# Windowed attention and dynamic depthwise convolution: group-norm statistics finished one row earlier, a reordered head, and output transposes written by image row

### What is the reference?

```python
def _gn(v, G=32, eps=1e-05):                      # group norm, 3 channels a group
    g = v.reshape(B_, G, C_ // G, H_, W_)
    m = jnp.mean(g, axis=(2, 3, 4), keepdims=True)
    s = jnp.var(g, axis=(2, 3, 4), keepdims=True)
    return ((g - m) / jnp.sqrt(s + eps)).reshape(v.shape)

# block 1: shifted-window attention (8x8 windows, shift 4, 6 heads of 16)
xw = windows(roll(_gn(x), -4))                    # 1024 windows x 64 tokens x 96
q, k, v = split(xw @ qkv_w.T + qkv_b)
attn = softmax(q * SCALE @ k.T + bias[rpb_table] + MASK)
x = x + roll(unwindow((attn @ v) @ proj_w.T + proj_b), +4)

# block 2: depthwise 7x7 convolution whose taps come from the pooled normalised image
g = _gn(x)
y = relu(batchnorm(g.mean(axis=(2, 3)) @ w1.T))
wdyn = (y @ w2.T + b2).reshape(b, c, 7, 7)
x = x + depthwise_conv(g, wdyn, pad=3) + bias
```

### What does the change do?

The statistics of the next image are taken six chunks a row instead of five, so that they are complete early in the last row but one. Their chain is split: sums and moments in half units 4 and 5 of that row, the group product and the variance in half unit 6, the square root in its last unit, the scale in the last row; its results are built in a tile of their own (`gnx`), and handed over by one copy.

In `head` the fifth half unit's scores move behind the hidden layer, and its maximum behind the padding of the columns. The two running sums are first reduced over 4 columns by one VectorE operation (`mom`), and `moments` multiplies 2 columns of it instead of 8; the square root and the mean's row of the second norm stand earlier on ScalarE, the steps of the variance are 3 instead of 5, and the long padding fills stand behind the short ones. `WARM_CONV` goes from 14 to 8.

The output transposes write each bank in the order of the image's rows (stride 32 in the bank), so that one evacuation moves 512 columns instead of two of 256 (in the first row block still two). The first image begins with an ordinary row instead of a `head`, with 24 filler products ahead of it and more fillers in its first two units.

```diff
-WARM_CONV = 14
+WARM_CONV = 8
+WARM_START = 24
 
 N_SETUP = 10
-N_GN = 14
-N_PREP = 19
+N_GN = 12
+N_PREP = 17
...
+            js = {(0, 0): [0], (1, 0): [1], (1, 1): [2], (2, 0): [3], (3, 0): [4], (3, 1): [5]}.get((k, h), [])
+            if isinstance(rr, int) and rr == ROWS // 2 - 1:
+                js = [j for j in js if odd == 0 and j < 2]
+            at = [6 * (odd - 1) + j for j in js]
+            return [(12 * rr + c, 6 * rr + c // 2, c % 2) for c in at]
...
-            src = ps_conv[m % 4][0:C, :].rearrange("c (i a w y) -> c i a y w", i=4, a=2, y=WS)
+            src = ps_conv[m % 4][0:C, :].rearrange("c (a y w) -> c a y w", a=2, y=WS)
+            if byh > 0:
+                dst = bass.AP(x1[:].tensor, (2 * byh + 1) * slot + BLK * quarter,
+                              [[BY * slot, C], [-3 * slot, 2], [W, WS], [1, BLK]])
+                return copy(dst, src)
             for par in range(2):
-                dst = stage(byh, par)[:, :, BLK * quarter:BLK * (quarter + 1)].rearrange("c y (i w) -> c i y w", w=WS)
-                last = copy(dst, src[:, :, par, :, :])
+                last = copy(stage(byh, par)[:, :, BLK * quarter:BLK * (quarter + 1)], src[:, par, :, :])
             return last
...
             def gn_sqrt(n):
                 act.wait_ge(s_gnvar, n + 1)
-                nc.scalar.activation(gst[:, 9:10], gst[:, 8:9], ACT.Sqrt).then_inc(s_gnsq, 1)
+                nc.scalar.activation(gnx[:, 9:10], gnx[:, 8:9], ACT.Sqrt).then_inc(s_gnsq, 1)
+
+            def gn_square(n):
+                act.wait_ge(s_bnst, CHUNKS * (n + 1))
+                means = bnst[:].rearrange("c n (h s) -> c s (n h)", h=2)[:, 1, :]
+                nc.scalar.activation(gch[:], means, ACT.Square).then_inc(s_gnsqd, 1)
...
-                if not start:
-                    square(b - 1, ROWS - 1, KU - 1)
                 evac_v(ua + 1, 1)
                 evac_q(ua + 3, 1)
-                exp(4, 2 * ua + 4)
+                moments_sqrt(b - 1)
                 evac_ot(ua, 0)
                 evac_pt(2 * ua + 2)
                 evac_k(ua + 3, 1)
-                if not start:
-                    moments_sqrt(b - 1)
+                mean_rows(b - 1)
...
             def gn_aggregate(b, link):
 
                 dve.wait_ge(s_bnst, CHUNKS * (b + 1))
+                both = bnst[:].rearrange("c n (h s) -> c s (n h)", h=2)[:, 1:3, :]
+                link(nc.vector.reduce_sum(gnx[:, 0:2], both, axis=AX.X))
+
+            def gn_moments(b, link):
                 half = CHUNK // 2
-                me, ve, mo, vo = bnst[:, :, 1], bnst[:, :, 2], bnst[:, :, 4], bnst[:, :, 5]
-                tt(gch[:, 0, :], me, mo, ALU.add)
-                tt(gch[:, 2, :], me, me, ALU.mult)
-                tt(gch[:, 3, :], mo, mo, ALU.mult)
-                link(tt(gch[:, 1, :], ve, vo, ALU.add))
-                link(tt(gch[:, 2, :], gch[:, 2, :], gch[:, 3, :], ALU.add))
-                link(stt(gch[:, 1, :], gch[:, 2, :], float(half), gch[:, 1, :], ALU.mult, ALU.add))
-                link(nc.vector.reduce_sum(gst[:, 0:2], gch[:, 0:2, :], axis=AX.X))
-                ts(gst[:, 12:13], gst[:, 0:1], half / (H * W), None, ALU.mult)
-                ts(gst[:, 13:14], gst[:, 1:2], 1.0 / (H * W), None, ALU.mult).then_inc(s_gnst, 1)
+                dve.wait_ge(s_gnsqd, b + 1)
+                link(nc.vector.reduce_sum(gnx[:, 2:3], gch[:], axis=AX.X))
+                link(ts(gnx[:, 3:4], gnx[:, 2:3], float(half), gnx[:, 1:2], ALU.mult, ALU.add))
+                ts(gnx[:, 12:13], gnx[:, 0:1], half / (H * W), None, ALU.mult)
+                ts(gnx[:, 13:14], gnx[:, 3:4], 1.0 / (H * W), None, ALU.mult).then_inc(s_gnst, 1)
 
             def group_variance(link, g, src, var_ready):
                 link(nc.vector.tensor_copy(g[:, 4:5], src[:, 0:1]))
-                link(nc.vector.tensor_copy(g[:, 6:7], src[:, 1:2]))
-                link(tt(g[:, 7:8], g[:, 4:5], g[:, 4:5], ALU.mult))
-                link(tt(g[:, 6:7], g[:, 6:7], g[:, 7:8], ALU.subtract))
-                ts(g[:, 8:9], g[:, 6:7], EPS, None, ALU.add).then_inc(var_ready, 1)
+                link(ts(g[:, 7:8], g[:, 4:5], g[:, 4:5], None, ALU.mult))
+                ts(g[:, 8:9], src[:, 1:2], g[:, 7:8], EPS, ALU.subtract, ALU.add).then_inc(var_ready, 1)
...
+            def gn_hand_over(b):
+
+                wait_past(dve, s_xn, UNITS * b)
+                nc.vector.tensor_copy(gst[:, 4:7], gnx[:, 4:7]).then_inc(s_gnok, 1)
...
+                        six = isinstance(r, int) and r == ROWS - 2
...
+                        if stats and six and i == 6:
+                            gn_variance(b + 1, gn_link[0])
                         if stats and final and i == 0:
-                            gn_aggregate(b + 1, gn_link[0])
+                            gn_scale(b + 1, gn_link[0])
                         if stats and final and i == 1:
-                            gn_finish(b + 1, gn_link[0])
+                            gn_hand_over(b + 1)
                         if left >= AHEAD - 1:
                             row_sum(i + AHEAD - 1, n + AHEAD - 1)
                             invert(i + AHEAD - 1, n + AHEAD - 1)
-                        if stats and final and i == 0:
-                            gn_variance(b + 1, gn_link[0])
-                        if stats and not final:
+                        if stats and six and i == 4:
+                            gn_aggregate(b + 1, gn_link[0])
+                        if stats and six and i == 5:
+                            gn_moments(b + 1, gn_link[0])
+                        if stats and not (isinstance(r, int) and r == 0):
                             for c, half, par in chunks_in(rr, odd, k, h):
...
-            def head(b, final_y):
+                    sums_reduced(b)
+
+            def head(b):
 
                 n = WG * b
                 add_bias(3, n + 3, False, 0)
                 row_max(3, n + 3)
                 row_sum(2, n + 2)
                 invert(2, n + 2)
-                if final_y:
-                    evac_y(b - 1, ROWS - 1, KU - 1)
-                add_bias(4, n + 4, False, 0)
+                evac_y(b - 1, ROWS - 1, KU - 1)
+                sums_reduced(b - 1)
                 row_sum(3, n + 3)
                 invert(3, n + 3)
-                row_max(4, n + 4)
+
+            def sums_reduced(b):
+                dve.wait_ge(s_acc, SUMS * (b + 1))
+                nc.vector.reduce_sum(mom[:].rearrange("p (i c) -> p i c", i=2), acc, axis=AX.X).then_inc(s_mom, 1)
...
+                if not final:
+                    next_group(b + 1, 4)
...
+                        if gn and i == 6:
+                            pe.wait_ge(s_ot, ua)
+                            gn_group(b + 1)
...
-                                pe.wait_ge(s_ot, ua)
-                                gn_group(b + 1)
-                                pe.wait_ge(s_gnvar, b + 2)
...
+                        if gn and i == 6:
+                            pe.wait_ge(s_gnvar, b + 2)
...
-            def head(b, start):
+            def head(b):
 
                 ua, n = UNITS * b, WG * b
                 transpose(0, n, 0)
                 pe.wait_ge(s_add, n + 3)
                 scores(1, n + 3, ua + 1, 1)
                 keys(ua + 2, 0, 2)
-                if not start:
-                    pe.wait_ge(s_v, ua + 1)
-                    project(ua - 1, KU - 1)
+                pe.wait_ge(s_v, ua + 1)
+                project(ua - 1, KU - 1)
                 attend(0, n, ua, 0)
                 transpose(1, n + 1, 0)
-                next_scores(b, 4)
-                if start:
-                    pe.wait_ge(s_v, 1)
-                else:
-                    pe.wait_ge(s_y, ua)
+                pe.wait_ge(s_y, ua)
                 val(ua + 1, 1)
-                if not start:
-                    pe.wait_ge(s_add, n + 5)
-                    moments(b - 1)
+                pe.wait_ge(s_add, n + 4)
+                moments(b - 1)
                 queries(ua + 3, 1, 3)
-                if not start:
-                    moments_square(b - 1)
+                moments_group(b - 1)
                 attend(1, n + 1, ua, 0)
                 transpose(2, n + 2, 0)
-                if not start:
-                    moments_group(b - 1)
+                mean_row(b - 1)
                 keys(ua + 3, 1, 3)
                 attend(0, n + 2, ua + 1, 1)
+                hidden(b - 1)
                 transpose(3, n + 3, 0)
-                if not start:
-                    mean_row(b - 1)
                 pe.wait_ge(s_v, ua + 2)
                 val(ua + 2, 2)
-                if not start:
-                    hidden(b - 1)
                 attend(1, n + 3, ua + 1, 1)
+                pe.wait_ge(s_mrow, b)
+                pe.wait_ge(s_ex, b)
+                next_scores(b, 4)
...
-                pe.wait_ge(s_acc, SUMS * (b + 1))
                 pe.wait_ge(s_y, UNITS * (b + 1))
-                total = ps_s[0:C, 0, 0:1]
```

(114 more changed lines are left out.)

68 lines of the change are left out of this document (27 added, 41 removed).

### What does the profiler show before the change?

How to read it: one execution, slowest core, us unless ns; L and a number is a source line. 1 busy time by engine, 2 the same in 40 slices (tenths; PEclk the granted TensorE clock), 3 DMA queues, 4 the chain that set the end, 5 groups by cost and what they waited for, 6 DMA issues and landing times.

```text
span 1664.4 us, 55293 instructions
## 1 busy us (share of the span) xinstructions
PE 1519.8 (91%) x22846; PEld 1102.2 (66%) x22846; DVE 1139.6 (68%) x1881; ACT 1201.8 (72%) x2012; POOL 1016.1 (61%) x829
## 2 busy tenths in 40 slices
PE   0689999989989999989988999998999999999896
PEld 0367777756667777767566777776757777777655
DVE  4558888875557888875554788886565677777444
ACT  0568898876368888877445889896745888989424
POOL 1368888863118888867013888885610888888400
PEclk9989999998999999988896999997899999999898
DMA  9103322212662223311454223221155311111065
GB/s 229 34 11 89 87 63 67 63 41 58 135 186 61 68 68 87 87 45 33 85 132 137 62 69 95 77 63 45 33 110 168 95 40 39 39 46 45 21 138 174
DMA packets 95198, 134.24 MB, mean 81 GB/s; under 512 B 18808, under 2 KB 68184, under 8 KB 94168
## 3 DMA queue, kind: packets, MB, share of 16 engines
q1 hardware_dynamic: 87656, 126.85, 30.0%
q10 hardware_dynamic: 7408, 5.61, 1.5%
HBM read 78.02 MB, written 27.70 MB: 64 GB/s over the span
## 4 chain that ended last, share of the span: by engine, by line
PE 61%; POOL 10%; DVE 8%; issue 6%; ACT 5%; DMA 4%; ACTq 3%; SPq 3%; POOLq 0%; DVEq 0%
PE ps_t L1057 9%; PE ps_s L1044 7%; PE ps_qk L1027 6%; PE ps_o L1070 6%; PE ps_vy L1078 5%; PE ps_vy L1077 5%; PE ps_qk L1023 5%; PE ps_vy L1033 5%; POOL area L388 4%; PE ps_t L1235 3%; SPq L263 2%; DVE area L802 2%; ACTq L665 2%; PE ps_qk L1235 2%; DVE mx L807 2%
## 5 line engine op out<-in xcount | busy, mean ns | idle before, releaser
L388 POOL TENSOR_TENSOR area<-area,mx 128x768 f32<-128x768 f32 x256 | 376.7, 1472 | 313.0 <-DVE mx L807 312.0
L393 POOL TENSOR_TENSOR area<-area,rc 128x768 f32<-128x768 f32 x256 | 376.6, 1471 | 139.3 <-DVE rc L815 139.3
L802 DVE TENSOR_TENSOR area<-ps_s,bias 128x768 f32<-128x768 f32 x256 | 245.0, 957 | 251.5 <-PE ps_s L1044 250.6
L510 ACT ACTIVATE area<-area 128x768 f32<-128x768 f32 x256 | 214.8, 839 | 86.4 <-POOL area L388 84.0
L807 DVE TENSOR_REDUCE mx<-area 128x12 f32<-128x768 f32 x256 | 243.7, 952 | 8.7
L811 DVE TENSOR_REDUCE sm<-area 128x12 f32<-128x768 f32 x256 | 241.4, 943 | 7.7 <-ACT area L510 7.4
L1057 PE MATMUL ps_t<-idn,area 128*128 128x128 f32 x1536 | 235.3, 292 | 11.9 <-issue 5.2
L514 ACT ACTIVATE area<-ps_t 128x768 f32<-128x768 f32 x256 | 203.7, 796 | 30.3 <-PE ps_t L1057 30.1
L1070 PEld LDWEIGHTS ps_o<-area,v 128*32 128x32 f32 x6144 | 130.3, 113 | 133.3 <-issue 86.3
L1077 PEld LDWEIGHTS ps_vy<-wp,area 96*128 96x128 f32 x1024 | 169.6, 197 | 65.8 <-issue 64.9
L1078 PE MATMUL ps_vy<-dg,xn 96*128 96x96 f32 x1024 | 202.9, 281 | 0.0
(11 more groups left out here) (145 smaller groups left out, 2068.0 us busy)
## 6 DMA issues: line engine op xcount, KB each, us to landing
x<-x SPq DMA_DIRECT2D x64, 408.0 KB, 5.2
out<-x SPq DMA_DIRECT2D x60, 384.0 KB, 4.7
slab<-in_x SPq DMA_DIRECT2D x32, 576.0 KB, 7.0
chunk<-in_x SPq DMA_DIRECT2D x96, 192.0 KB, 2.4
area<-toep SPq DMA_DIRECT2D x96, 128.0 KB, 3.5
slab<-toep SPq DMA_DIRECT2D x80, 128.0 KB, 3.2
slab<-in_x SPq DMA_DIRECT2D x32, 192.0 KB, 6.5
x<-in_x SPq DMA_DIRECT2D x4, 768.0 KB, 16.7
```

The lines of the kernel that those rows point to most:

```text
L388: nc.gpsimd.tensor_tensor(s[i % 4], s[i % 4], mx[i % 4][:].unsqueeze(2).broadcast_to([P, GH, N]), ALU.subtract).then_inc(s_sub, 1)
L393: nc.gpsimd.tensor_tensor(s[i % 4], s[i % 4], rc[i % 4][:].unsqueeze(2).broadcast_to([P, GH, N]), ALU.mult).then_inc(s_p, 1)
L802: tt(s[i % 4].rearrange("p (e j a) k -> p e j (a k)", e=2, a=2), ps_s[:, :, 0:2 * P].rearrange("p j (e n) -> p e j n", e=2), term, ALU.add ...
```

### How long did it take before?

| what | value |
|---|---|
| time, median of 3 runs | 1667.57 us (1662.45 to 1667.6) |
| the profiled execution | 1666.26 us, span 1664.4 us |
| granted TensorE clock, mean | 0.956 of full speed |
| TensorE matmul busy | 1519.8 us (91%) |
| ScalarE busy | 1201.8 us (72%) |
| VectorE busy | 1139.6 us (68%) |
| GpSimd busy | 1016.1 us (61%) |
| chain that ended last, by engine | PE 61%, POOL 10%, DVE 8%, ACT 5%, DMA 4% |

### Did it help?

The edit saved 4.4% of the run time.

| kernel | time, median | span of the profiled execution | mean granted clock |
|---|---|---|---|
| before | 1665.01 us (1659.41 to 1667.6, 4 runs) | 1664.4 us | 0.956 |
| after | 1591.21 us (1587.84 to 1594.22, 4 runs) | 1590.8 us | 0.962 |

A forecast was written before the change was run, and what follows sets the result against it. TensorE was taken to set the pace, with gains where it stands still or runs at lower clock. Terms of 17, 20, 3 and perhaps 1 us summed to 41; 36 were kept, giving 1631 us, range 1610 to 1654 us.

The forecast's parts named there:

- a sum of 41: All predicted gains together, 41 us; 36 us kept, since an extra chunk in each row and newly formed waits give some back.
- The norm chain: Last row: TensorE's waits and low clock lose 5.7 us an image; spread over two rows, 17 us gained for three.
- Head and taps: First moment product to first convolution product: a shorter chain saves 6 to 7 us an image, 20 us for three.
- The fewer fillers: Ahead of the convolution: fewer filler products matter only if the taps arrive earlier, which was predicted; no size of its own.
- The last image: Head and taps of the last image: predicted to gain 3 us.
- The start: Start of the first image: predicted to give perhaps 1 us.
- Behind the convolution: From the first convolution product to the next image's second row: forecast at 0 us.
- The output transposes: Output stage: TensorE leads at 0.87 us for two banks, last stores wait on DMA; halving the evacuations gives about nothing.
- the strongest case against the change: Output stages: stride 32 doubles transposes' 0.44 us a bank, four stages grow by 56 us, about 1687 us; slower given 0.11.

### Why the kernel became faster, and why by twice the forecast

The main cause is in the last two rows of the first three images. TensorE sets the pace, and the norm chain of the next image (the small steps that turn its group-norm statistics into mean and scale) made it stand still there, and run at half clock behind that. Spread over two rows, the chain costs next to nothing: these six rows fall from 253.1 to 220.3 us in the profiled executions, 32.8 of 73.6 us, two ordinary rows having 72.2 us. With the chain put back into the last row the kernel took 1614.1 us instead of 1591.2, and with that chain and filler products in its waits 1600.9 us.

The gain in the profiled executions was 37.6 us above the forecast: 15.8 us from the chain, 13.1 from behind the convolution, 8.2 from the start, and 5 that the forecast had kept back from a sum of 41 for new waits and an extra chunk a row, less 4.9 in the last image. No loss of 5 us shows: an ordinary row takes 36.1 us with six chunks as with five, and the chain in its new place costs 1.2 to 1.3 us an image, which the 32.8 us already contain.

**The norm chain, forecast at 17 us: the direction was right, the size was the step that failed.** The forecast took the first image's ten microseconds around the wait, lost work of 5.7 us, and multiplied by three. TensorE's two waits alone are that much, 16.6 us in the three images. What failed is the clock's part, which was read in one image, the mildest: there the last two rows were 81.2 us at a mean clock of 0.96, in the second and third 85.9 and 86.0 us at 0.88. The windows of all three images were there to be read. The second image's last row before, from the chain's second wait on, and the same products after:

```profile
736.16 1.07 PE L1070 MATMUL ps_o<-area,v 128*32 128x64 f32 x24 [2.73 <-DVE gst L766]
...
754.76 0.68 PE L1044 MATMUL ps_s<-kk,q 32*64 32x128 f32 x24
```

```profile
703.67 0.65 PE L1091 MATMUL ps_o<-area,v 128*32 128x64 f32 x24 [0.57 <-ACT area L518]
...
714.30 0.68 PE L1065 MATMUL ps_s<-kk,q 32*64 32x128 f32 x24
```

They take 18.6 us before and 10.6 us after. These 8.0 us and the waits of 2.8 and 2.7 us make up nearly all of the 13.7 us by which the two rows exceeded two ordinary ones. In the first image only some 3.4 us behind the wait were at half clock.

That the same chain costs a varying amount shows in the run with the chain put back, where the three clocks were 0.92, 0.96 and 0.92 and 21.3 us came back in these rows instead of 32.8: 12.4 us of waits and a rest of 8.9 us, where the kernel before had 16.6 and 16.2 us; the rest is the clock's by difference. So the clock's share is sure in kind, but not in size.

The Trainium skill ("TensorE: Matmul & The Clock Gate", section "HAM oscillation — how this bites in real kernels") tells of the same mechanism, products slowed behind waits (there for a DMA), and puts the penalty at half of the throttled time. These traces agree on the mechanism. The window behind the chain's first wait in the second image, before the change:

```profile
734.20:754.60 20.40, 18.44 (x190) 0.50 0.33 81
```

TensorE is busy for 18.44 of 20.4 us, and all of it at 0.50, that is 1.2 GHz. Half of the 20.4 us would be 10.2 us; measured on the products it was 8.0 us.

**Head and taps, forecast at 20 us for three images: right.** From the last row's end to the first convolution product 20.1 us went in three images, 17.6 of them behind the first moment product. In the first image the scale came 8.1 us behind the first moment product instead of 15.4, and the wait for the square root fell from 3.8 to 1.5 us. No run put the old head back, so what each of its steps gave is not shown. The fewer fillers count because the taps come earlier, as the forecast had it: in the kernel before, TensorE waited 1.5 to 1.8 us for the taps behind its 14 fillers in each of these images. In the changed kernel with 14 of them the convolution starts 30.3 us behind the first moment product instead of 25.6, at the fillers' end, and the kernel takes 1600.2 us.

**The last image, forecast to gain 3 us: it lost 1.9.** From its first moment product to the first convolution product it takes 21.4 instead of 24.7 us, 3.3 us less, as forecast. But with 8 fillers TensorE runs out of work before the taps arrive and starts the convolution at half clock, and the rest takes 76.4 instead of 74.5 us. Another 3.3 us were lost ahead of the moments, where the clock was already down; the 8 fillers come behind that and are not its cause. The line of the timeline after, and the window from that product on:

```profile
1514.40 3.68 PE L1249 MATMUL ps_qk<-x,slab 128*64 128x256 f32 x16 [4.34 <-DMA slab<-toep]
...
1514.40:1524.40 10.00, 10.00 (x68) 0.74 0.45 74
```

The first 16 products take 3.68 us there, and 1.99 us in the kernel before.

**The start, forecast at 1 us: 9.2 us.** The forecast gave no reason for its 1 us. With the special head the first image's first row was 49.9 us, with TensorE waiting for 9.3 us in it and at half clock for part of the rest; the ordinary row has 37.5 us at full clock, and 37.2 us without any of the new fillers. The row begins 3.2 us later, behind the fillers. The better order is the cause, the fillers are not shown to be.

**Behind the convolution, forecast at 0: 13.1 us.** The output transposes were judged rightly. TensorE passes a bank in 0.44 us with or without a stride of 32, and with the old transposes and evacuations the kernel took 1591.7 us against 1591.2. So the strongest case against the change, strided writes at half speed, did not come about. The gain lies in the next image's first row and was not in the sum at all, which counted the moved chunks as a cost only. In the first image's stretch it is the chunk statistics that no longer stand in that row. There VectorE waited 4.8 us for a chunk before the change, and TensorE 2.4 us for VectorE; with the old loads put into the changed kernel, together with the old chain, VectorE waited 5.03 us, TensorE 3.5 us, and the stretch took 27.2 us instead of the 22.2 us with the old chain alone. The largest single piece, 6.6 us behind the second image's output, goes with a clock of 0.62 before and 0.80 after; TensorE ran at half clock for some 30 us there before and for some 13 us after. The wait ahead of it is no shorter (5.24 us before, 7.28 after), and with the old loads the loss did not return. Its cause stays open.

### What carries over to other kernels?

Where TensorE sets the pace, read the granted clock of every repetition of a stretch beside its busy time, not of the first alone: two waits of 5.6 us together cost up to 13.7 us here. A serial chain of small steps costs little when other products stand between its steps (1.2 to 1.3 us an image here). Fillers hold the clock without a cost of their own only if they end when the awaited data comes: too many delayed three convolutions by 3 to 5 us each, too few let the fourth start at half clock.

### What did the runs show of the hardware that was not expected?

A step on 96 x 1 numbers can take as long as GpSimd's large operation. In the kernel before, from the timelines of POOL and DVE in the first image's last row:

```profile
343.20 1.47 POOL L393 TENSOR_TENSOR area<-area,rc 128x768 f32<-128x768 f32 x1 [2.46 <-DVE rc L815]
...
343.37 1.31 DVE L764 TENSOR_TENSOR gst<-gst 96x1 f32<-96x1 f32 x1
```

The squaring of the mean, two operands of SBUF, ends with GpSimd's operation, at 344.67 and 344.68 us; in the head, where GpSimd is idle, it takes 0.15 us. After the change the step has one tensor operand and a scalar:

```profile
320.31 0.21 DVE L772 TENSOR_SCALAR gnx<-gnx 96x1 f32<-96x1 f32 x1
```

GpSimd is busy there as well, from 320.06 us on for 1.00 us, and the step takes 0.21 us. In the chain put back into the last row it took 0.21 us too, beside the same operation of GpSimd: 1.1 of the 1.4 us by which the second wait fell in the first image, from 2.5 to 1.1 us. The Trainium skill ("SBUF — State Buffer", section "Who interferes with whom") says that a VectorE instruction with two inputs of SBUF contends with a GpSimd instruction that reads SBUF; these two rows agree.

Float32 transposes that write their bank with a stride of 32 elements take as long as contiguous ones: 0.87 us for eight in both kernels.
